# Shift weights of the softmax in two columns beside one half of the value weights

**Profile.** One profiled execution on the slowest core, in us unless ns is written; L12 is line 12 of the kernel. 1 busy time (PEld: TensorE's weight loads), 2 busy tenths in 40 slices (PEclk: granted clock), 3 DMA queues, 4 the chain that ended last, 5 costly groups with the idle time before them and its releaser, 6 DMA issues.

```text
span 251.6 us, 5498 instructions
## 1 busy us (share of the span) xinstructions
PE 247.0 (98%) x2004; PEld 244.5 (97%) x2004; DVE 162.3 (65%) x382; ACT 155.3 (62%) x399; POOL 122.1 (49%) x104
## 2 busy tenths in 40 slices
PE   8999999999999999999999999999999999999995
PEld 7999999999999999999999999999999999999994
DVE  1238676666677665666777666666776667667664
ACT  3432677766666677666666677666666776666673
POOL 4724425556665443566665444466654444562220
PEclk9999999999999999999999999999999999999999
DMA  6900145535354544545553554352545555433304
GB/s 231 348 14 0 48 123 168 167 92 165 126 168 150 163 148 132 161 113 154 166 164 134 158 168 167 131 162 90 171 132 165 162 167 152 142 128 106 104 22 147
DMA packets 32714, 35.26 MB, mean 140 GB/s; under 512 B 4016, under 2 KB 19632, under 8 KB 32688
## 3 DMA queue, kind: packets, MB, share of 16 engines
q1 hardware_dynamic: 32256, 34.75, 44.2%
q10 hardware_dynamic: 432, 0.17, 0.2%
HBM read 18.65 MB, written 16.25 MB: 139 GB/s over the span
## 4 chain that ended last, share of the span: by engine, by line
PE 95%; DVE 3%; ACT 1%; issue 0%; DVEq 0%; ACTq 0%
PE o_ps L274 36%; PE v_ps L274 18%; PE t_ps L274 17%; PE s_ps L274 17%; PE v_ps L355 2%; PE o_ps L268 1%; PE v_ps L394 1%; PE s_ps L268 1%; DVE v_l L578 0%; ACT a_cut L499 0%; ACT e_nat L489 0%; DVE t_l L572 0%; DVE x_l L565 0%; DVE a_blocks L585 0%; PE v_ps L350 0%
## 5 line engine op out<-in xcount | busy, mean ns | idle before, releaser
L242 POOL TENSOR_TENSOR a_l<-a_keys,a_h 128x512 fp32r<-128x512 f32 x30 | 38.9, 1298 | 102.1 <-ACT a_h L484 102.1
L489 ACT ACTIVATE e_nat<-s_ps,exp_bias 128x256 f32<-128x256 f32 x64 | 29.8, 471 | 67.4 <-DVE exp_bias L599 67.4
L250 POOL TENSOR_TENSOR x_h<-x_col,zeros 128x512 fp32r<-128x512 f32 x32 | 41.5, 1296 | 15.7 <-PE o_ps L274 11.6
L585 DVE STREAM_TRANSPOSE a_blocks<-a_cut 128x512 f32<-128x512 f32 x30 | 21.4, 712 | 34.9 <-ACT a_cut L499 34.9
L252 POOL TENSOR_TENSOR x_l<-x_col,x_h 128x512 fp32r<-128x512 f32 x32 | 41.5, 1295 | 2.5
L565 DVE SCALAR_TENSOR_TENSOR x_l<-o_ps,rT,x_h 128x256 fp32r<-128x256 f32 x64 | 28.0, 479 | 17.1 <-ACT x_h L469 17.1
L499 ACT ACTIVATE a_cut<-e_nat,neg_alpha_p,r_den 128x256 f32<-128x256 f32 x60 | 32.8, 594 | 7.1 <-DVE r_den L603 7.1
L469 ACT ACTIVATE x_h<-o_ps,rT 128x256 fp32r<-128x256 f32 x64 | 27.0, 474 | 7.0 <-PE o_ps L274 4.5
L572 DVE SCALAR_TENSOR_TENSOR t_l<-t_ps,h0T,t_h 128x256 fp32r<-128x256 f32 x64 | 28.0, 479 | 1.2 <-ACT t_h L475 0.9
L475 ACT ACTIVATE t_h<-t_ps,h0T 128x256 fp32r<-128x256 f32 x64 | 26.2, 458 | 2.3 <-DVE h0T L633 2.3
L274 PE MATMUL o_ps<-x_l,w_h 128*128 128x256 f32 x128 | 26.2, 286 | 0.0
(11 more groups left out here) (101 smaller groups left out, 529.5 us busy)
## 6 DMA issues: line engine op xcount, KB each, us to landing
x_col<-in_x_columns SPq DMA_DIRECT2D x32, 256.0 KB, 3.2
out<-o_sb SPq DMA_DIRECT2D x31, 256.0 KB, 3.2
a_dram<-a_blocks SPq DMA_DIRECT2D x30, 256.0 KB, 2.1
a_keys<-a_dram SPq DMA_DIRECT2D x120, 64.0 KB, 2.0
wv_in<-in_wv_rows SPq DMA_DIRECT2D x2, 256.0 KB, 5.6
wk2T_in<-in_wk_columns SPq DMA_DIRECT2D x1, 257.0 KB, 4.3
wp_in<-in_wp_rows SPq DMA_DIRECT2D x1, 256.0 KB, 2.9
we_in<-in_we_rows SPq DMA_DIRECT2D x1, 256.0 KB, 3.8
```

The costliest lines, as they stand in the source:

```text
L242: nc.gpsimd.tensor_tensor(a_l[:, i % 2].rearrange("p k (s b j) -> p (k s) b j", s=ST, b=QB), keys_of(i), a_h[:, i % 2].bitcast(F32).rearra ...
L250: nc.gpsimd.tensor_tensor(x_h[:, j % 2], x_col[:, j % NX], zeros[:], ALU.add).then_inc(xh_done, 1)
L489: last = activation(e_nat[:, s, :], s_ps[:, s, :], ACT.Exp, bias=exp_bias[:, s:s + 1], accum_out=den[:, s:s + 1])
```

**Old kernel.**

| | us |
|---|---|
| time, median of 3 runs (251.99 to 253.74) | 252.11 |
| the profiled execution: its time | 253.48 |
| its span | 251.6 |
| TensorE matmuls busy (PE) | 247.0 (98%) |
| VectorE busy (DVE) | 162.3 (65%) |
| ScalarE busy (ACT) | 155.3 (62%) |
| GpSimd busy (POOL) | 122.1 (49%) |

**Computes.**

```python
x = x + (u @ W_u)[:, None, :] + x @ W_e          # u = gelu(cond @ W_proj + b_proj)
Q2 = x @ Wq2 + bq2;  K2 = x @ Wk2 + bk2
V  = concat([cond, x]) @ Wv + bv
A2 = Q2 @ K2.T / 16                              # per batch, 256 x 256
A  = softmax(A2) - alpha * softmax(A1)           # A1 is constant along its rows
out = x + A @ V
```

**Patch.** The two spare columns of the value weights' high part now hold the shift weights' high part (256) and low part (257); the low-part weights of the values have 256 columns only. VectorE adds the two columns of each row after the product, into a tile of its own, in an operation ahead of the row maximum; the bias is formed from that tile. The values of the next batch wait for that sum and no longer for the bias. The two memsets of the spare columns go. The shift loses no term: high x high and high x low come from the first product, and low x high from the third, which now also has low x low.

```diff
-        wv_l = sb("wv_l", [P, DT, VN], F32R)
+        wv_l = sb("wv_l", [P, DT, D], F32R)
+        shift = sb("shift", [P, ST])
...
-                    nc.gpsimd.memset(wv_h[:, :, D:VN].bitcast(F32), 0.0)
-                    nc.gpsimd.memset(wv_l[:, :, D:VN].bitcast(F32), 0.0).then_inc(pad_made, 1)
...
-                    last = split_product(v_ps[:, k, 0:VN],
-                                         [(x1_h[:, n, c, c0], wv_h[:, c, :]) for c in range(DT)]
-                                         + [(x1_h[:, n, c, c0], wv_l[:, c, :]) for c in range(DT)]
-                                         + [(x1_l[:, n, c, c0], wv_h[:, c, :]) for c in range(DT)])
+                    split_product(v_ps[:, k, 0:VN], [(x1_h[:, n, c, c0], wv_h[:, c, :]) for c in range(DT)])
+                    split_product(v_ps[:, k, 0:D], [(x1_h[:, n, c, c0], wv_l[:, c, :]) for c in range(DT)], start=False)
+                    last = split_product(v_ps[:, k, 0:VN], [(x1_l[:, n, c, c0], wv_h[:, c, :]) for c in range(DT)], start=False)
...
                 pe.wait_ge(vl_done, i + 1)
-                pe.wait_ge(bias_done, i + 1)
+                pe.wait_ge(shift_done, i + 1)
                 values(i + 1)
...
+            def row_shift(i):
+                dve.wait_ge(vh_done, i + 1)
+                if i >= 1:
+                    dve.wait_ge(bias_done, i)
+                nc.vector.tensor_reduce(shift[:], v_ps[:, :, D:VN], AX.X, ALU.add).then_inc(shift_done, 1)
...
             def exponent_bias(i):
 
-                shift = v_ps[:, :, D:D + 1].rearrange("p s o -> p (s o)")
-                dve.wait_ge(vh_done, i + 1)
                 dve.wait_ge(max_done, i + 1)
-                stt(out=neg_top[:], in0=neg_max[:], scalar=c0_col[:], in1=shift, op0=ALU.subtract, op1=ALU.subtract).then_inc(top_done, 1)
+                dve.wait_ge(shift_done, i + 1)
+                stt(out=neg_top[:], in0=neg_max[:], scalar=c0_col[:], in1=shift[:], op0=ALU.subtract, op1=ALU.subtract).then_inc(top_done, 1)
...
-            stt(out=wv_l[:, :, D:D + 1], in0=v_ps[:, :, D:D + 1], scalar=SCALE, in1=wv_h[:, :, D:D + 1].bitcast(F32),
+            stt(out=wv_h[:, :, D + 1:VN], in0=v_ps[:, :, D:D + 1], scalar=SCALE, in1=wv_h[:, :, D:D + 1].bitcast(F32),
                 op0=ALU.mult, op1=ALU.subtract).then_inc(prep_sb["w2l"], 1)
...
                     x1_low(i + 1)
+                row_shift(i)
                 maximum(i)
                 exponent_bias(i)
...
             t_low(B - 1)
+            row_shift(B - 1)
             maximum(B - 1)
             exponent_bias(B - 1)
             v_low(B - 1)
```

More of the change, by code:

```diff
@@ L120, in build @@
         zeros_made = sem("zeros_made")
-        pad_made = sem("pad_made")
         prep_pe = {n: sem("pe_" + n) for n in ("u", "r", "h", "h0", "heads", "sums", "c")}
@@ L130, in build @@
         v_done, vh_done, vl_done = sem("v_done"), sem("vh_done"), sem("vl_done")
-        s_done, max_done, top_done, bias_done = sem("s_done"), sem("max_done"), sem("top_done"), sem("bias_done")
+        s_done, max_done, shift_done, top_done, bias_done = sem("s_done"), sem("max_done"), sem("shift_done"), sem("top_done"), sem("bias_done")
         e_done, rden_done, a_done = sem("e_done"), sem("rden_done"), sem("a_done")
@@ L252, in _ @@
                 nc.gpsimd.tensor_tensor(x_l[:, j % 2], x_col[:, j % NX], x_h[:, j % 2].bitcast(F32), ALU.subtract).then_inc(xs_done, 1)
-                if j == 0:
-                    nc.gpsimd.memset(wv_h[:, :, D:VN].bitcast(F32), 0.0)
-                    nc.gpsimd.memset(wv_l[:, :, D:VN].bitcast(F32), 0.0).then_inc(pad_made, 1)
                 if j >= 4:
@@ L345, in last_transposes @@
                 pe.wait_ge(vl_done, B)
-                pe.wait_ge(bias_done, B)
+                pe.wait_ge(shift_done, B)
                 for s in range(ST):
@@ L406, in _ @@
             rows_of_x1(1)
-            pe.wait_ge(pad_made, 1)
             for n in ("vh", "vl", "w2h", "w2l"):
@@ L437, in _ @@
             pe.wait_ge(vl_done, B - 1)
-            pe.wait_ge(bias_done, B - 1)
+            pe.wait_ge(shift_done, B - 1)
             values(B - 1)
@@ L508, in _ @@
                 activation(h_h[:, t, :], v_ps[:, t, 0:D], ACT.Copy, scale=SCALE).then_inc(prep_sb["hh"], 1)
-            act.wait_ge(pad_made, 1)
             activation(wv_h[:, :, D:D + 1], v_ps[:, :, D:D + 1], ACT.Copy, scale=SCALE).then_inc(prep_sb["w2h"], 1)
@@ L590, in maximum @@
                 nc.vector.tensor_reduce(neg_max[:], s_ps[:], AX.X, ALU.max, negate=True).then_inc(max_done, 1)
+            def row_shift(i):
[3 more added lines that the diff above has]
+                nc.vector.tensor_reduce(shift[:], v_ps[:, :, D:VN], AX.X, ALU.add).then_inc(shift_done, 1)
             def exponent_bias(i):
-                shift = v_ps[:, :, D:D + 1].rearrange("p s o -> p (s o)")
-                dve.wait_ge(vh_done, i + 1)
                 dve.wait_ge(max_done, i + 1)
-                stt(out=neg_top[:], in0=neg_max[:], scalar=c0_col[:], in1=shift, op0=ALU.subtract, op1=ALU.subtract).then_inc(top_done, 1)
+                dve.wait_ge(shift_done, i + 1)
+                stt(out=neg_top[:], in0=neg_max[:], scalar=c0_col[:], in1=shift[:], op0=ALU.subtract, op1=ALU.subtract).then_inc(top_done, 1)
                 dve.wait_ge(top_done, i + 1)
-                stt(out=exp_bias[:], in0=neg_top[:], scalar=c0_col[:], in1=shift, op0=ALU.add, op1=ALU.add).then_inc(bias_done, 1)
+                stt(out=exp_bias[:], in0=neg_top[:], scalar=c0_col[:], in1=shift[:], op0=ALU.add, op1=ALU.add).then_inc(bias_done, 1)
             def denominator(i):
@@ L634, in _ @@
             dve.wait_ge(prep_sb["vh"], 1)
-            tt(wv_l[:, :, 0:D], wv2_in[:], wv_h[:, :, 0:D].bitcast(F32), ALU.subtract).then_inc(prep_sb["vl"], 1)
+            tt(wv_l[:], wv2_in[:], wv_h[:, :, 0:D].bitcast(F32), ALU.subtract).then_inc(prep_sb["vl"], 1)
             t_low(0)
@@ L708, in _ @@
             x1_low(B - 1)
+            row_shift(B - 2)
             maximum(B - 2)
```

**Forecast.** TensorE, busy for 98% of the span, was taken to bound the kernel; minus 0.1 to 0.4 us for the columns and plus 0.1 to 0.2 us at the end made about minus 0.1 us: 252.0 us, range 251.4 to 253.0.

**Effect.** New time over old: 1.1041, so slower.

The changed kernel takes 279.28 us (median of 6 runs, 278.39 to 279.93) against 253.0 us for the kernel before, measured beside it: a ratio of 1.1041 with a 95% interval of 1.1019 to 1.1063. It is 26 us slower; the prediction had 252.0 us.

The account below looks back on a forecast made before the run.

Parts of the forecast that it names:

- the new operation: One more small VectorE operation a batch, between x1's low part and the row maximum: 0.1 to 0.15 us; 0.1 to 0.2 at the end.
- the loop over VectorE and ScalarE: From x1's high part through maximum, bias, exponential and a_h to the next: the addition should just fit, steady batches staying TensorE's.
- the room under TensorE's 7.13 us: Slack in the loop each batch: a 0.13 us gap between a_h and x1's high part, and some 0.1 us more on ScalarE.
- The saved columns: Low-part product of the values, four matmuls a batch, two of 258 columns fewer: saves 0.4 us at most, 0.1 by column count.
- The way to slower that the prediction named: Addition costs its full 0.22 us against 0.13 us of room: 0.09 us a batch, 254.7 us; slower by over 1%: 0.06.
- The relaxed wait: Wait of TensorE's values: relaxing it frees little, as their predecessor normally ends later than the bias; no size given.
- The removed memsets: Early on an engine that nobody waits for; no time given for them.

**Why the prediction was wrong.**

The prediction said 252.0 us, within 1% of the kernel before; it was 279.28 us, 10% slower. The main cause: the row shift moved from PSUM to SBUF, so the operations that form the exponent's bias read two tensors from SBUF, and such an operation of VectorE stood still and ended only with the GpSimd instruction beside it. `exp_bias`, the second of these operations, on two elements per partition, went from 0.22 to 1.33 us in 27 of 32 batches, and in each of them ended within 0.02 us of GpSimd's instruction. With the sum of the two columns written to PSUM instead, the kernel took 252.22 us; with the kernel before altered only in that the shift was copied to SBUF, 280.07 us.

**The step that failed.** The prediction added only the new operation, the sum, to the loop over VectorE and ScalarE, found that it fits, and concluded that the steady batches stay TensorE's. The two operations of the bias, which were already there, it left at what they cost; that term was put at nothing without a reason, and measured 1.2 us in a usual batch (1.11 us of `exp_bias`, 0.07 us of the operation ahead of it). It had the price of a small operation from `exp_bias` itself, 0.22 us, a row in which the second tensor came from PSUM. The change alters that operand, and the price with it. The Trainium skill's page "SBUF — State Buffer", section "SBUF: two separate sides", states the rule: VectorE and GpSimd share a pair of ports, taken as an exclusive lock for a whole instruction, and a VectorE operation with two inputs from SBUF needs it against a GpSimd operation that reads SBUF. The trace agrees: in a usual batch the bias ended at 127.91 us and GpSimd's instruction at 127.89 us, and with GpSimd's instructions cut in halves the bias took 0.78 us.

The trace of the kernel before had the sign already. Its timeline at the start holds two subtractions of the same form, both with two tensors from SBUF:

```profile
5.85 1.41 POOL L252 TENSOR_TENSOR x_l<-x_col,x_h 128x512 fp32r<-128x512 f32 x1
...
6.83 0.98 DVE L619 TENSOR_TENSOR w_l<-we_in,w_h 128x512 fp32r<-128x512 f32 x1 [0.71 <-ACT w_h L463]
...
17.52 0.68 DVE L635 TENSOR_TENSOR wv_l<-wv_in,wv_h 128x512 fp32r<-128x512 f32 x1
```

The first, begun while GpSimd was at work until 7.26 us, took 0.98 us; the second, with GpSimd idle, 0.68 us; the first again, in the changed kernel, where GpSimd happened to be idle then, 0.69 us. In the steady batches of the kernel before each two-tensor operation of VectorE took one tensor from PSUM.

**From 1.1 us a batch to 26 us.** The prediction had the loop right: x1's parts, maximum, bias, exponential, normalisation and a_h follow one another on VectorE and ScalarE, and it put the room under TensorE's 7.13 us at about 0.2 us. The runs confirm the size. From the start of `neg_top`, the first of the bias's two operations, to the exponential it was 0.98 us with the bias formed from one tensor and two scalars, 1.26 us with GpSimd's instructions in halves and 1.69 us (127.95 - 126.26) in the changed kernel; a batch took 7.40, 7.69 and 8.09 us, nearly one for one. With the sum in PSUM the stretch is 0.50 us, so the loop alone would take 7.40 - 0.48 = 6.92 us and TensorE's 7.12 us decides; in the changed kernel the exponentials of the two batches ahead of the last, with GpSimd idle and the bias short, do follow after 6.92 and 6.93 us. In the changed kernel the loop decides by 8.09 - 7.13 = 0.96 us a batch. `exp_bias` was long in 27 of 32 batches (30.0 us more in all, at 1.11 us each), and 27 x 0.96 = 25.9 us, against 26.3 us measured.

**The saved columns.** The prediction gave 0.1 to 0.4 us for four matmuls a batch with 256 instead of 258 columns. With the sum in PSUM, where this saving is left alone with the new operation, the ratio was 0.9974 (0.9949 to 0.9999), which is 0.0 to 1.3 us; the medians differ by 0.3 us. In the traces a batch there takes 7.114 us against 7.140 us, and its twelve matmuls of the values 1.42 us against 1.45; over 30 batches that makes 0.8 us, an estimate. So the sign was right, and the size was rather put too low.

**The new operation.** It was put at 0.1 to 0.15 us on the loop, and at 0.1 to 0.2 us at the end of the kernel. In the run with the sum in PSUM it cost nothing in either place: 2.08 us from x1's low part to the exponential, as before, and 4.95 us from the last scores but one to the last, as before. The row maximum starts 0.07 us later, but `neg_top` follows it after 0.04 us where it was 0.11 us. The way to slower that the prediction named, 254.7 us by this operation's full length, was thus not the one that came.

**The relaxed wait.** It was said to free little, rightly as far as was tried: in the kernel before, TensorE never stood for the bias (its one wait is 1.2 us at the start), and with the shift copied to SBUF there, and the old wait for the bias kept, the time was 280.07 us against 279.28 us of the changed kernel. It could be relaxed only because the shift had left PSUM, and that move is what cost the 26 us. The removed memsets lie ahead of the first batch and show nowhere.

**What to carry to other kernels.**

When a change moves an operand from PSUM to SBUF, price again every operation that reads it, the unchanged ones too: with two tensors from SBUF, a VectorE operation of 0.22 us waited up to a whole GpSimd instruction of 1.29 us. Where GpSimd works all the time in long instructions, leave one of the two tensors in PSUM, as the kernel with the sum in PSUM did (252.22 us); a form with one tensor and per-partition scalars didn't wait either, but it takes two operations for one, and the kernel with it took 262.86 us. And the room of the second-longest loop (0.2 us of 7.13 here) is the figure that says whether such a wait costs anything.

**What the runs showed of the hardware.**

The wait was nearly the longest possible in each of the 27 batches, and not by chance. `neg_top`, the first of the bias's two operations, waits for GpSimd's x_h to end, GpSimd goes on with x_l some 0.08 us later, and `exp_bias`, which needs `neg_top`, arrives at the same moment (126.58 and 126.61 us by the records) and sits through the whole of x_l. The first wait lines the second up with the start of the next instruction: halving the instructions gave 0.78 us, again a whole one. In the last batch, with another GpSimd operation beside it (a_l, 267.00 to 268.28 us), it was `neg_top` that took 0.83 us and ended at 268.29 us; `exp_bias`, behind it, took 0.22 us.

Scalars per partition read from SBUF don't count as a second tensor: with `c0` and the shift both so given, no operation exceeded 276 ns beside a GpSimd instruction under way.

The start of the program shows the wait in both directions. VectorE makes two additions there, each of two tensors from SBUF, near GpSimd's first x_l. In the kernel before:

```profile
5.51 0.62 DVE L616 TENSOR_TENSOR we_in<-we_in,ident 128x128 f32<-128x128 f32 x2 [4.38 <-DMA we_in<-in_we_rows]
```

and in the changed kernel:

```profile
5.66 1.58 DVE L616 TENSOR_TENSOR we_in<-we_in,ident 128x128 f32<-128x128 f32 x2 [4.53 <-DMA we_in<-in_we_rows]
...
5.82 1.27 POOL L252 TENSOR_TENSOR x_l<-x_col,x_h 128x512 fp32r<-128x512 f32 x1
```

In the first, GpSimd's x_l (5.85 us) came just behind the second addition, and took 1.41 us, the longest of 94 GpSimd operations on tiles of this size; the others took at most 1.31 us. In the second, x_l came 0.05 us ahead of the second addition and took 1.27 us, and VectorE's pair took 1.58 us instead of 0.62. That GpSimd waited for VectorE in the first is read from these times and wasn't tried alone. Nor do the runs show what decides when both come together: by the records `exp_bias` begins 0.02 to 0.03 us ahead of x_l in all 27 batches, and yet it's the one that waits.
